# Row gathers of a graph kernel, issued without a limit on the row numbers

### What is the reference?

```python
# x: (10000, 128); adj: (10000, 10000); edge_index: (2, 524288), numbers up to 32767
x = x + relu(adj @ (item_feat @ W_item.T + b_item) + layernorm(x) @ W_user.T + b_user)
y = layernorm(x)
h = (y @ W_gat).reshape(M, 4, 4)                 # M = 10000 nodes, 4 heads, 4 experts
src, dst = edges and self loops                  # too large a src is clamped, such a dst is dropped
e = leaky_relu(a_src[src] + a_dst[dst], 0.2)
alpha = segment_softmax(e, dst)
scores = layernorm(segment_sum(h[src] * alpha, dst) + b_gat).mean over heads
out = x + sum over the top 2 experts of softmax(scores) * (gelu(y @ W1 + b1) @ W2 + b2)
```

### What does the change do?

The gathers of the second pass are issued without `bounds_check` and `oob_is_err`. The scatter of the first pass and the gather of the third part keep theirs.

```diff
 nc.gpsimd.indirect_dma_start(
     gath[:, i % NG, t, :], None, table,
-    bass.IndirectOffsetOnAxis(ap=source[:, n:n + 1], axis=0),
-    bounds_check=N - 1, oob_is_err=False).then_inc(s_gath[i % NG], 16)
+    bass.IndirectOffsetOnAxis(ap=source[:, n:n + 1], axis=0)).then_inc(s_gath[i % NG], 16)
```

### Where does the old version spend its time?

The page is one execution under the profiler, slowest core; times in us unless marked ns, Lnnn a source line. Parts: engine busy times, 40 slices in busy tenths (PEclk is TensorE's granted clock), DMA queues, the critical chain, the costliest instruction groups (busy, mean ns, idle before and its releaser), DMA issues. The chain is left out here.

```text
span 2529.3 us, 38220 instructions
## 1 busy us (share of the span) xinstructions
PE 2157.0 (85%) x10080; PEld 1146.6 (45%) x10080; DVE 2164.3 (86%) x4852; ACT 1047.4 (41%) x2928; POOL 1029.5 (41%) x1007
## 2 busy tenths in 40 slices
PE   3599998989899899999999999893458888888887
PEld 3233343334344344554545544462235555555555
DVE  7699999999899897887888888773578999999994
ACT  2201111111111114877777777662234454444442
POOL 5400000000000006767677676103777777777500
PEclk9799999999999999999999999996568988888998
DMA  7599999999999999999999999996112222222200
GB/s 138 152 263 268 261 272 267 242 254 284 264 280 269 256 285 285 258 252 233 269 245 239 254 252 235 225 224 143 23 31 56 60 41 60 60 56 61 58 26 16
DMA packets 872083, 469.06 MB, mean 185 GB/s; under 512 B 83233, under 2 KB 863601, under 8 KB 871362
## 3 DMA queue, kind: packets, MB, share of 16 engines
q1 hardware_dynamic: 444386, 246.59, 41.3%
q10 hardware_dynamic: 396192, 211.20, 35.7%
q0 software_dynamic: 31296, 8.92, 3.8%
HBM read 449.33 MB, written 17.20 MB: 184 GB/s over the span
## 5 line engine op out<-in xcount | busy, mean ns | idle before, releaser
L806 PE MATMUL acc<-turned,h_items 128*128 128x512 f32 (+1 forms) x3120 | 1398.3, 597 | 78.3 <-DVE turned L1058 76.5
L1058 DVE STREAM_TRANSPOSE turned<-raw 128x2048 f32<-128x2048 f32 (+3 forms) x360 | 875.4, 2432 | 111.3 <-DMA raw<-in_adj_dram 83.6
L806 PEld LDWEIGHTS acc<-turned,h_items 128*128 128x128 f32 x3120 | 576.6, 193 | 764.2 <-issue 568.1
L719 POOL DMA_INDIRECT edge_lists<-pay,slot x480 | 467.1, 973 | 919.9 <-DVEq L373 749.1
L1326 POOL DMA_INDIRECT gath<-node_table,source x480 | 495.2, 1032 | 152.6 <-issue 145.5
L924 ACT ACTIVATE side_lane<-iota_lane,lane_edge 128x128 bf16<-128x128 bf16 x1472 | 441.3, 387 | 137.0 <-issue 66.0
L1694 DVE CUSTOM_DVE_ANT_0 junk<-as_rows,maskT 128x384 bf16<-128x384 f32 x640 | 319.5, 553 | 23.9 <-PE as_rows L1362 21.7
L1026 DVE TENSOR_SCALAR hot_blk<-iota_tail,valid 128x80 bf16<-128x80 bf16 x1472 | 241.4, 266 | 36.8 <-PE hist_ps L767 33.6
L1362 PE MATMUL as_rows<-asT,part_sel 96*128 96x384 bf16 x640 | 196.9, 359 | 73.8 <-DVE mx L1694 72.7
L1411 PE MATMUL experts<-w_sb,hidden 128*128 128x128 f32 x1184 | 192.2, 315 | 0.0
L1411 PEld LDWEIGHTS experts<-w_sb,hidden 128*128 128x128 f32 x1184 | 176.5, 224 | 27.6 <-issue 26.3
(11 more groups left out here) (269 smaller groups left out, 1791.7 us busy)
## 6 DMA issues: line engine op xcount, KB each, us to landing
raw<-in_adj_dram SPq DMA_DIRECT2D x456, 256.0 KB
raw<-in_adj_dram ACTq DMA_DIRECT2D x456, 256.0 KB
raw<-in_adj_dram ACTq DMA_DIRECT2D x228, 320.0 KB
raw<-in_adj_dram SPq DMA_DIRECT2D x228, 320.0 KB
lane_bc<-edge_lanes SPq DMA_DIRECT2D x20, 768.0 KB, 6.5
edge_lists<-pay,slot POOLq DMA_INDIRECT x480
gath<-node_table,source POOLq DMA_INDIRECT x480
x_rows<-x ACTq DMA_DIRECT2D x20, 256.0 KB, 4.5
```

Source lines behind the costliest of these rows:

```text
L719: nc.gpsimd.indirect_dma_start(lists, bass.IndirectOffsetOnAxis(ap=slot[:, j:j + 1], axis=0), pay[:, j:j + 1], None, bounds_check=NBLK * C ...
L806: mm = nc.tensor.matmul(acc[par][:, 0:cols], h_items[:, COFF[c] + b, :], t[:, 0:cols // 32, b, :], start=False, stop=False, skip_group_che ...
L1058: v.transpose(turned[:, c % NT, 0:n].rearrange("p (g w) -> p g w", g=groups), span[:, 0:groups, piece * nb * 32:(piece + 1) * nb * 32]).th ...
```

### How fast was the old version?

| | us |
|---|---|
| median of 3 runs | 2531.9 (2523.14 to 2539.21) |
| the profiled execution's own time | 2531.08 |
| span of its trace | 2529.3 |
| busy: TensorE, VectorE, ScalarE, GpSimd | 2157.0, 2164.3, 1047.4, 1029.5 |
| gathers, busy | 495.2, in 480 instructions |
| first and last gather begin | 1744.7, 2384.9 |

### Did it help?

The edit hardly moved the run time (-0.29%).

Without the limit the kernel took 2525.23 us (median of 20 runs, 2519.94 to 2528.39) against 2531.82 us (20 runs, 2523.14 to 2539.21): a ratio of 0.9971, with a 95% interval of 0.9963 to 0.9979. That is 7.3 us faster (5.3 to 9.4), from 0.0029 x 2531.8. The profiled execution took 2526.03 us, with a span of 2524.2 us.

A forecast was written before the change was run, and what follows sets the result against it. The prediction took the GpSimd gather pitch to bound only the head of the second pass, TensorE's second expert layer behind it. About 0.1 us less pitch, 2.4 us for each of five batches, gave about 12 us: 2,520 us, between 2,488 and 2,540.

The forecast's parts named there:

- no change beyond 1%: Whole kernel: time within 1% of before, chance 0.66, against 0.24 for faster and 0.10 for slower by over 1%.
- Where it counts: Head of the second pass: VectorE waits five times for gathered rows, all before 1910 us; a faster gather is worthless later.
- What sets the pace behind the first five batches: Second pass after 1910 us: the chain goes through TensorE's second expert layer, which comes 33.7 to 34.7 us apart.
- The ceiling: VectorE's waits for gathered rows: a gather cheap enough to end every one would give 46.6 us.
- The size of the step: Second-pass gathers: pitch falls by about 0.1 us to 1.21 us, 2.4 us for each batch.
- the 29 ns register move: Ahead of each second-pass gather: can go if it loads the limit; alone it would give 3.5 us.
- The number of batches: Head of the second pass: five batches that VectorE waits for, about 12 us together.
- The comparison: Inside each gather's 1.007 us on GpSimd: a comparison with the limit that can go; no row prices it.
- The other side: Second-pass gathers: an unlimited gather takes a longer GpSimd path; at 1.50 us pitch the kernel takes about 2,600 us.

### Why the prediction held, and which of its terms were too large

The prediction said 2,520 us, in a range of 2,488 to 2,540 us, with no change beyond 1% as the likeliest. The kernel took 2525.23 us, 7.3 us less than before (0.9971, from 0.9963 to 0.9979). The range is wide and holds no change at all as well, so the time alone says little of the mechanism; the runs do.

**The main cause.** A gather without the limit occupies GpSimd for 0.955 instead of 1.007 us, and only the gathers of the first batches of the second pass are on the path: there VectorE waits for their rows, 46.6 us before and 41.1 us after. With the limit off in the first five batches alone the ratio was the same 0.9971 (0.9959 to 0.9984).

**Where it counts: right.** The prediction placed the gain where VectorE waits for gathered rows, in the first five batches, and called a faster gather worthless behind them, where VectorE waits for TensorE. With half of the gathers of the last fifteen batches taken off GpSimd and replaced by plain loads of other rows, 236 us of its time, the ratio was 0.999 (0.9981 to 0.9999). With the limit off there alone, two runs gave 0.9985 and 0.999. Some 0.1% stays without an explanation.

**What sets the pace behind the first five batches: only partly.** The prediction read the chain of work there as one through TensorE's second expert layer. That layer is on it, but as a small part. Of the chain of the kernel before between 1910 and 2400 us, by line:

```profile
by line: DVE junk L1694 35.5%; DVE x1u L1761 12.5%; PE experts L1411 9.6%; issue 6.6%; PE as_rows L1362 3.5%; DVE pay_res L1676 3.3%; DVE hotT L1640 2.5%; PE hid L1394 2.4%; PE experts L1407 1.3%; DVE pay_e L1658 1.1%; DVE mx L1694 1.1%; DV
```

VectorE's masked maxima (`junk`) are 35.5% of it and the second expert layer (L1411) is 9.6%. That the gathers are off the path there holds all the same.

**The ceiling: right.** The prediction called the 46.6 us of waits the most that a cheaper gather could give. With half of the gathers of the first five batches taken off GpSimd in the same way the waits fell to 1.0 us, and the kernel took 47 us less (0.9814, from 0.9789 to 0.9838).

**The size of the step: about twice what was measured.** The prediction estimated that the pitch from one gather to the next would fall by about 0.1 us, which made 12 us over five batches. This is the term that was mis-sized: the pitch fell by 52 ns, from 1.31 to 1.26 us. A side term of it failed altogether, the 29 ns register move ahead of each gather, which was counted at 3.5 us. All 480 moves are gone, and the idle time before the gathers is 145.4 us where it had been 145.5 us. An instruction inside a gap that something else holds open is not a part of the sum.

**The number of batches: four and a little, not five.** The prediction counted five waits alike, but the fifth was only 1.0 us long and could give no more than that. With measured terms the sum is at most 4 x 24 x 0.052 + 1.0 = 6.0 us. Counted from the first gather, VectorE started on the fifth batch 5.0 us earlier in the trace after than in the one before, and 7.3 us (5.3 to 9.4) was measured at the end.

**The comparison.** The prediction took the saving inside the gather for that of a comparison and had no row for it. With gathers of 128, 64 and 32 rows side by side in one execution the limit cost 61, 42 and 41 ns in the median: most of it comes with each instruction and not with each row. The Trainium skill says in "DMA: Bandwidth & Descriptors", section "SWDGE vs HWDGE vs iDMA", that for DMAs issued from GpSimd a program on its cores works out the descriptors. The traces fit that: GpSimd itself is busy 0.955 us with each such gather, and 52 ns longer when the instruction carries the limit.

**The other side.** A longer path without a limit, with a pitch above 1.40 us, did not show: the pitch was 1.26 us.

### What carries over to other kernels?

Price a cheaper instruction by the batches in which someone waits for it: 480 gathers each became 52 ns shorter in the median, 25 us in all, and only the hundred or so that VectorE waited for came back as time. Before counting a small instruction that will vanish, see whether it fills the gap that it stands in, or only lies in it. Where a pipeline starts with a queue of small gathers on one engine, putting plain loads in the place of half of them at the head, whatever rows they bring, shows at once what the wait is worth, here 47 us, against the 7 us of trimming each one.

### What did the runs show of the hardware?

A gather's time on GpSimd hardly depends on its rows: 956 ns for 128 rows, 925 ns for 64 and 880 ns for 32, medians of one execution without the limit, so 96 rows more cost 76 ns. A batch of such gathers is paid mostly by the instruction. The Trainium skill says of descriptor generation, in "DMA: Bandwidth & Descriptors", section "Anatomy of one DMA — SWDGE (gpsimd) path", that many descriptors can be emitted before the added cost shows; these medians agree as far as they go, with 0.8 ns for each row more on some 0.9 us.

The gap of 0.30 us between two gathers stayed the same with the limit's register move and without it.
